# Edge keys written into the scatter ring by GpSimd, instead of loaded from DRAM

### What does this kernel compute?

```python
edge_index = jnp.stack([src, dst])
x = x + _L0_gnn_ref(_layernorm(x, axis=-1), edge_index, ...)
x = x + _L0_ffn_ref(_layernorm(x, axis=-1)[None], ...)[0]
x = x + _L1_gnn_ref(_layernorm(x, axis=-1), edge_index, edge_attr_256, ...)
x = x + _L1_ffn_ref(_layernorm(x, axis=-1)[None], ...)[0]
x = x + _L2_gnn_ref(_layernorm(x, axis=-1), edge_attr_20, ..., edge_index)
...

def _L1_gnn_ref(x, edge_index, edge_attr, Wq, bq, Wk, bk, Wv, bv, We, Ws, bs):
    ...
    e = (edge_attr @ We).reshape(-1, H, C)
    k_j = k[src] + e
    v_j = v[src] + e
    q_i = q[dst]
    alpha = jnp.sum(q_i * k_j, axis=-1) / jnp.sqrt(jnp.float32(C))
    ...                                          # softmax over the edges of one dst
    out = jax.ops.segment_sum(v_j * alpha[:, :, None], dst, num_segments=n)

def _L2_gnn_ref(x, rbf, Wf1, bf1, Wf2, bf2, Wu1, ..., ei):
    row, col = (ei[0], ei[1])                    # src, dst
    filt = jax.nn.silu(rbf @ Wf1 + bf1) @ Wf2 + bf2
    msg = x[col] * filt
    agg = jax.ops.segment_sum(msg, row, num_segments=x.shape[0])
    ...
```

### What was edited?

The keys stay on the chip as floats (`keys_f`, cast once by VectorE in the place stage). Before the eight scatters of an item, GpSimd copies the two keys of each row from `keys_f` into the ring. The load of an item is then of attributes alone. For the narrow table it goes to a buffer of its own (`taken`), where the eight rows of a partition are contiguous on both sides, and GpSimd copies it into the ring too. The wide ring holds four items instead of two; to make room, some buffers of the place stage share memory. The pair tables, their stores and their loads are gone.

```diff
 class RowScatter:
-    RING, TILES_AN_ITEM = 2, 8
+    TILES_AN_ITEM = 8
...
+        self.joined = ctx.enter_context(core.nc.semaphore(f"{name}_rows_joined"))
...
     def open(self, core, ctx, name):
         self.row = ctx.enter_context(core.nc.sbuf_tensor(name, [P, self.RING, self.TILES_AN_ITEM, self.width + 2], F32))
+        if self.narrow:
+            self.taken = ctx.enter_context(core.nc.sbuf_tensor(name + "_taken", [P, self.RING, self.TILES_AN_ITEM, self.width], F32))
...
         if j >= self.RING:
             sp.wait_ge(self.scattered[k], j // self.RING * self.TILES_AN_ITEM * 16)
-        sp.dma_start(self.row[:, k, :, 0:self.width], of(self.attributes)).then_inc(self.loaded[k], 16)
-        sp.dma_start(self.row[:, k, :, self.width:], of(self.pairs)).then_inc(self.loaded[k], 16)
+        sp.dma_start(self.taken[:, k] if self.narrow else self.row[:, k, :, 0:self.width], of(self.edges)).then_inc(self.loaded[k], 16)
 
     def scatter(self, pool, j):
         k = j % self.RING
-        pool.wait_ge(self.loaded[k], (j // self.RING + 1) * 32)
+        pool.wait_ge(self.loaded[k], (j // self.RING + 1) * 16)
+        at = slice(j * self.TILES_AN_ITEM, (j + 1) * self.TILES_AN_ITEM)
+        if self.narrow:
+            self.nc.gpsimd.tensor_copy(self.row[:, k, :, 0:self.width], self.taken[:, k]).then_inc(self.joined, 1)
+        self.nc.gpsimd.tensor_copy(self.row[:, k, :, self.width:], self.keys[:, :, at].rearrange("p e t -> p t e")).then_inc(self.joined, 1)
+        pool.wait_ge(self.joined, (j + 1) * (2 if self.narrow else 1))
         for t in range(self.TILES_AN_ITEM):
...
 def place_stage(...):
-        begin_hi, begin_lo = st.sb("begin_hi", [P, G, 2, W], FP16), st.sb("begin_lo", [P, G, 2, W], FP16)
+        begin_hi, begin_lo = (bits[:].rearrange("p n j u b -> p (n j u b)").bitcast(FP16)[:, k * G * 2 * W:(k + 1) * G * 2 * W].rearrange("p (g s a) -> p g s a", s=2, a=W)
+                              for k in range(2))
...
-        hit = st.sb("hit", [P, 2, 2, 8, W])
+        hit = hi_hot
...
-                sp.wait_ge(paired, 4)
-                for s in range(2):
-                    sp.dma_start(pair_rows[s].rearrange("(c p t) e -> p c (t e)", p=P, t=CT),
-                                 pairs[:, s].rearrange("p (c t) e -> p c (t e)", t=CT)).then_inc(pairs_stored, 16)
-                sp.wait_ge(pairs_stored, 32)
...
-                act.wait_ge(split_done, 1)
                 act.wait_ge(loaded, 48)
-                for s in range(2):
-                    for e in range(2):
-                        nc.scalar.copy(pairs[:, s, :, e], raw[:, (s + e) % 2, :]).then_inc(paired, 1)
...
                 ch.link(nc.vector.tensor_copy(split[:], cut))
+                ch.add(nc.vector.tensor_copy(keys_f[:], raw[:]))
...
-        dst_rows = RowScatter(core, ctx, "dst", by_dst, a["edge_attr_256"], pair_rows[0], place[:, 0])
-        src_rows = RowScatter(core, ctx, "src", by_src, a["edge_attr_20"], pair_rows[1], place[:, 1])
+        dst_rows = RowScatter(core, ctx, "dst", 4, by_dst, a["edge_attr_256"], keys_f, place[:, 0])
+        src_rows = RowScatter(core, ctx, "src", 2, by_src, a["edge_attr_20"], keys_f[:, ::-1], place[:, 1])
```

More of the change, by code:

```diff
@@ L962, with __init__ @@
 class RowScatter:
-    RING, TILES_AN_ITEM = 2, 8
-    def __init__(self, core, ctx, name, table, attributes, pairs, place):
-        self.nc, self.table, self.attributes, self.pairs, self.place = core.nc, table, attributes, pairs, place
-        self.width, self.row = attributes.shape[1], None
+    TILES_AN_ITEM = 8
+    def __init__(self, core, ctx, name, ring, table, edges, keys, place):
+        self.RING = ring
+        self.nc, self.table, self.edges, self.keys, self.place = core.nc, table, edges, keys, place
+        self.width, self.narrow = edges.shape[1], edges.shape[1] < P
         self.loaded = [ctx.enter_context(core.nc.semaphore(f"{name}_rows_loaded{k}")) for k in range(self.RING)]
+        self.joined = ctx.enter_context(core.nc.semaphore(f"{name}_rows_joined"))
         self.scattered = [ctx.enter_context(core.nc.semaphore(f"{name}_rows_scattered{k}")) for k in range(self.RING)]
@@ L1012, in load @@
             if j == 0:
-                for k in range(RowScatter.RING):
+                for k in range(self.rows.RING):
                     self.rows.load(sp, k)
-            self.rows.load(sp, j + RowScatter.RING)
+            self.rows.load(sp, j + self.rows.RING)
     def scatter(self, pool):
@@ L1023, in finish, with place_stage @@
         assert self.last == self.rows.items
-        for k in range(RowScatter.RING):
-            pool.wait_ge(self.rows.scattered[k], self.rows.items // RowScatter.RING * RowScatter.TILES_AN_ITEM * 16)
-def place_stage(core, x, consts, keys, base, count, place, pair_rows, share):
+        for k in range(self.rows.RING):
+            pool.wait_ge(self.rows.scattered[k], self.rows.items // self.rows.RING * RowScatter.TILES_AN_ITEM * 16)
+def place_stage(core, x, consts, keys, base, count, place, keys_f, share):
     G, W, HB = ETILES // 8, TILES, 200
@@ L1035, in place_stage @@
     BIT = 128.0
-    row = share.rows.row
     with Stage(core, "place") as st:
@@ L1060, in place_stage @@
         scratch = begin[:].rearrange("p g a -> p (g a)").bitcast(I32)
-        pairs = row[:, 0].rearrange("p t d -> p (t d)")[:, 0:4 * ETILES].rearrange("p (s n e) -> p s n e", s=2, e=2)
-        names = ("loaded", "chain", "split_done", "cleared", "paired", "pairs_stored", "bits_made", "bits_turned", "bits_copied", "lo_made", "hi_made",
+        names = ("loaded", "chain", "split_done", "cleared", "bits_made", "bits_turned", "bits_copied", "lo_made", "hi_made",
                  "counted", "kept", "compared", "marked", "ranked0", "summed", "based", "begun")
-        (loaded, chain, split_done, cleared, paired, pairs_stored, bits_made, bits_turned, bits_copied, lo_made, hi_made,
+        (loaded, chain, split_done, cleared, bits_made, bits_turned, bits_copied, lo_made, hi_made,
          counted, kept, compared, marked, ranked0, summed, based, begun) = map(st.sem, names)
@@ L1300, in _ @@
                                                     counts[g // (G // 2)][:, g % (G // 2), :, 7, :], ALU.add))
-                flat = lambda v: v[:].rearrange("p g s a -> p (g s a)")
+                flat = lambda v: v.rearrange("p g s a -> p (g s a)")
                 whole = begin[:].rearrange("p g a -> p (g a)")
@@ L2721, in gnn_ffn_kernel @@
         place = ctx.enter_context(nc.sbuf_tensor("place", [P, 2, ETILES], I32))
+        keys_f = sb("keys_f", [P, 2, ETILES])
         by_dst, by_src = dram("by_dst", (EPAD, D + 2)), dram("by_src", (EPAD, a["edge_attr_20"].shape[1] + 2))
-        pair_rows = [dram("pairs_dst", (EPAD, 2)), dram("pairs_src", (EPAD, 2))]
         partial, carry = dram("partial", (EPAD, ROW)), dram("carry", (ETILES, ROW - 1))
         partial_f, carry_f = dram("partial_f", (EPAD, D + 1)), dram("carry_f", (ETILES, D))
-        dst_rows = RowScatter(core, ctx, "dst", by_dst, a["edge_attr_256"], pair_rows[0], place[:, 0])
-        src_rows = RowScatter(core, ctx, "src", by_src, a["edge_attr_20"], pair_rows[1], place[:, 1])
+        dst_rows = RowScatter(core, ctx, "dst", 4, by_dst, a["edge_attr_256"], keys_f, place[:, 0])
+        src_rows = RowScatter(core, ctx, "src", 2, by_src, a["edge_attr_20"], keys_f[:, ::-1], place[:, 1])
         with ExitStack() as rows_on_chip:
             dst_rows.open(core, rows_on_chip, "dst_row")
-            place_stage(core, a["x"], a["consts"], (a["dst"], a["src"]), base, count, place, pair_rows, dst_rows.share(14))
+            place_stage(core, a["x"], a["consts"], (a["dst"], a["src"]), base, count, place, keys_f, dst_rows.share(14))
             with ExitStack() as own:
```

### Where does the old version spend its time?

One profiled execution on the slowest core, in us unless ns is written; L12 is line 12 of the kernel. 1 busy time (PEld: TensorE's weight loads), 2 busy tenths in 40 slices (PEclk: granted clock), 3 DMA queues, 4 the chain that ended last, 5 costly groups with the idle time before them and its releaser, 6 DMA issues. The chain is left out here.

```text
span 6119.1 us, 77495 instructions
## 1 busy us (share of the span) xinstructions
PE 4417.1 (72%) x22360; PEld 3322.9 (54%) x22360; DVE 2831.6 (46%) x6161; ACT 1767.2 (29%) x4410; POOL 2846.4 (47%) x2755
## 2 busy tenths in 40 slices
PE   6796087777777672599789999734999648773187
PEld 5553066655656561366567777623777536662154
DVE  8766363466666663200155555415111425553722
ACT  4453022022222220111144554411333213331112
POOL 0153576577777773677554454330000067774000
PEclk6556588888888886699899999975999867786577
DMA  1163276677878772211245455311000046674000
GB/s 27 33 184 95 53 211 176 214 240 234 251 236 248 236 235 84 45 18 18 38 113 133 128 138 133 104 47 42 1 0 0 25 120 192 195 199 135 19 0 21
DMA packets 712804, 706.93 MB, mean 116 GB/s; under 512 B 307218, under 2 KB 626237, under 8 KB 712093
## 3 DMA queue, kind: packets, MB, share of 16 engines
q0 software_dynamic: 137392, 358.26, 20.2%
q1 hardware_dynamic: 408614, 172.36, 11.8%
q10 hardware_dynamic: 166630, 174.25, 9.2%
HBM read 446.81 MB, written 257.84 MB: 115 GB/s over the span
## 5 line engine op out<-in xcount | busy, mean ns | idle before, releaser
L993 POOL DMA_INDIRECT by_dst<-dst_row,place x416 | 410.4, 987 | 563.9 <-DVEq L1334 269.8
L2068 POOL DMA_INDIRECT fl_far<-x_table,fl_index x416 | 414.9, 997 | 462.5 <-DVEq L2234 337.8
L1514 PE MATMUL ps<-a_w,a_edge_t 128*128 128x256 f32 x1664 | 466.3, 431 | 103.1 <-DVE a_far L1642 103.1
L1769 POOL DMA_INDIRECT a_far<-src_table,a_index x416 | 460.2, 1106 | 132.0 <-issue 123.8
L1487 POOL DMA_INDIRECT xn_sb<-q_table,a_index x416 | 442.3, 1063 | 168.6 <-issue 116.2
L1487 POOL DMA_INDIRECT a_far<-kv_table,a_index x416 | 448.2, 1077 | 126.8 <-issue 120.1
L993 POOL DMA_INDIRECT by_src<-src_row,place x416 | 407.6, 980 | 178.8 <-issue 129.1
L2126 PE MATMUL ps<-fl_w,fl_hid 128*128 128x256 f32 x1664 | 477.6, 410 | 0.0
L1642 DVE TENSOR_TENSOR a_far<-ps,a_far 128x1024 f32<-128x1024 f32 x208 | 253.7, 1221 | 412.3 <-DMA a_far<-kv_table,a_index 397.1
L1514 PEld LDWEIGHTS ps<-a_w,a_edge_t 128*128 128x128 f32 x1664 | 347.5, 220 | 160.2 <-issue 108.3
L1994 POOL DMA_INDIRECT starts_opening<-dst_table,starts_key_i x4 | 4.3, 1066 | 866.5 <-DMA starts<-starts_zero 865.6
(11 more groups left out here) (445 smaller groups left out, 10451.0 us busy)
## 6 DMA issues: line engine op xcount, KB each, us to landing
partial<-a_out ACTq DMA_DIRECT2D x208, 546.0 KB
a_edge<-by_dst SPq DMA_DIRECT2D x104, 516.0 KB, 5.1
partial_f<-fl_out ACTq DMA_DIRECT2D x26, 2056.0 KB, 10.2
dst_row<-in_edge_attr SPq DMA_DIRECT2D x52, 1024.0 KB
f_w<-in_L_ffn_W SPq DMA_DIRECT2D x4, 2048.0 KB, 11.2
by_dst<-dst_row,place POOLq DMA_INDIRECT x416
xn_sb<-q_table,a_index POOLq DMA_INDIRECT x416
a_far<-kv_table,a_index POOLq DMA_INDIRECT x416
```

Source lines behind the costliest of these rows:

```text
L993: self.nc.gpsimd.indirect_dma_start(out=self.table, out_offset=bass.IndirectOffsetOnAxis(ap=self.place[:, n:n + 1], axis=0), in_=self.row[ ...
L1514: last = nc.tensor.matmul(ps[:, PROJ[v], t * D:(t + 1) * D], edge_t[:, v, t, k, :], w_sb[:, k, :], start=(k == 0), stop=(k == KD - 1))
L1769: gathered[b].count(nc.gpsimd.indirect_dma_start(out=far[:, b, u, :], out_offset=None, in_=src_table, in_offset=bass.IndirectOffsetOnAxis( ...
L2068: gathered[q].count(nc.gpsimd.indirect_dma_start(out=far[:, q, t, :], out_offset=None, in_=table, in_offset=bass.IndirectOffsetOnAxis(ap=i ...
```

### What were the times without the change?

| | |
|---|---|
| median of 3 runs | 6108.26 us (6100.62 to 6127.89) |
| profiled execution, its own time | 6121.05 us |
| span of its profile | 6119.1 us |
| PE busy | 4417.1 us (72%) |
| DVE busy | 2831.6 us (46%) |
| ACT busy | 1767.2 us (29%) |
| POOL busy | 2846.4 us (47%) |
| DMA queue q1, by which SyncE loads | 408614 packets, 172.36 MB, 11.8% of 16 engines |
| DMA packets under 512 B | 307218 of 712804 |
| mean granted TensorE clock | 0.805 of full speed |

### What was predicted before the run?

It took the kernel as stages with barriers, bounded by no one engine, a scatter counting only where it finishes last. Terms 1 + 6 + 2 - 6 = 3 us on 6108 gave no change: 6112 us, from 6090 to 6145.

### Did it help?

The kernel now needs 0.62% more time.

The changed kernel takes 6152.22 us (median of 10 runs, 6144.97 to 6160.96) against 6114.91 us for the kernel before in the same rounds (10 runs, 6100.62 to 6127.89): ratio 1.0062, interval 1.0050 to 1.0074. It is slower by some 37 us, where no change was forecast with 6112 us and a range up to 6145. The profiled execution took 6146.51 us.

The account below looks back on a forecast made before the run.

Parts of the forecast that it names:

- the price of an item: Item of eight scatters, narrow table: GpSimd copies of 0.25 and 0.15 us plus a 0.1 us wait, 0.5 us in all.
- The slack: Expert stage: GpSimd's work ends at 2991.5, VectorE's last sum at 3010.0, so about 18 us of added work is hidden.
- The form of the sum: Expert stage: 48 items times 0.5 us is 24 us, against 18 us of slack, so the stage grows by some 6 us.
- The forecast's own rival, 6155 us: Expert stage: copies costing 1.3 us an item, as GpSimd pays to change, bring 62 - 18 = 44 us; slower had chance 0.18.
- The 1 and the 2 us that the sum had besides: Two terms of the forecast's sum 1 + 6 + 2 - 6 = 3 us, which it does not tie to named stages.
- VectorE's cast of the keys: Added work: one VectorE cast of 128x832, estimated at about 0.9 us.
- The norm stages: Five stages closed by SyncE's last load: two items add 0.5 to 1.0 us, lost issue returns 0.6; near zero or 1 us.
- The other stages with scatters: Stages with a scatter besides the expert and norm stages: 18 us of slack or more.
- What was to come back: Start of four stages: weights queued behind the loads land 1 to 3 us sooner, about 6 us back.

### Why the prediction of no change was wrong

The main cause: GpSimd's queue became the last thing in the expert stage. That stage scatters 48 items of the narrow table and went from 517.8 to 550.2 us; VectorE waited 39 us at its end. With the narrow table's keys loaded from DRAM as before and the rest of the change kept, the kernel took 6119.4 us beside 6117.3 us for the kernel before (ratio 1.0004, 0.9990 to 1.0018), against the ratio of 1.0062 of the whole change.

**The step that failed: the price of an item.** It was put at 0.5 us: two copies of 0.25 and 0.15 us and a wait of 0.1 us. It measured 0.96 us (11.17 us an item against 10.21). The copies were about right, 0.27 and 0.2 us. The wait was not: behind it GpSimd stood idle for 0.80 us before the first scatter. The copy's signal isn't what takes so long: the sequencer's register move for that scatter begins within 0.05 us of the copy's end. But from this move to the scatter's start are 0.76 us, and the engine idles through them; otherwise the sequencer works ahead and this time runs beneath earlier scatters. With the copies queued two scatters earlier, and so the wait long fulfilled, the gap behind the copies was 0.16 us, that at the head of an item the usual 0.30, an item took 10.55 instead of 11.17 us, and the kernel 6118.6 us. So of the 0.96 us that an item grew, 0.62 us is the place of the wait and 0.34 us the copies. Leaving out the copy of the attributes alone gave 6143.9 us, 11 us less in the stage.

**The slack was smaller, too.** It was read as 18 us, from GpSimd's last scatter to VectorE's last sum. But each engine closes a stage with a drain, whose row in the profile ends only after the engine's last work. The kernel before, the expert stage (count, duration, first and last start):

```profile
L501 POOLq DRAIN  x1: 15502/15502/15502, 2980.0 to 2980.0; - x1
```

The changed kernel:

```profile
L501 POOLq DRAIN  x1: 10351/10351/10351, 3030.2 to 3030.2; - x1
```

The drain is queued some scatters before the last and is over at 2980.0 + 15.5 = 2995.5 us, 4.0 us behind the end of the last scatter (2991.5); in the changed kernel at 3040.5 us, again 4.0 us behind (3036.5). By the Trainium skill (Perfetto Trace Analysis, DMA Instruction — SWDGE (GPSIMD)), the profiler's end of such an instruction is the end of descriptor generation and not of the movement of data. The trace agrees: a scatter's row is 0.97 us long, and it lands 2.2 us after its start. That is not all of the 4.0 us; the rest is not explained here. The true slack was 3010.0 - 2995.5 = 14.5 us. With the wide table alone changed, which leaves GpSimd's work in this stage as before, it was 13.0 us.

**The sum with the measured terms.** From the barrier before to the end of the drain GpSimd needed 2995.5 - 2493.5 = 502.0 us before and 3040.5 - 2491.5 = 549.0 us after, 47 us more, or 0.98 us for each of 48 items. The rows of single items account for 46 of the 47 (48 times 0.96). 47 less 14.5 is 32.5 us; the stage grew by 32.4. The form of the sum was right, work of GpSimd less the slack of the stage; with 0.5 and 18 it gave 6. The forecast's own rival, 6155 us, came close to the 6152 measured, in part by luck. It had the place right, but a cost of 1.3 us an item and a slack of 18 us, both too high, so that it put 44 us on a stage that grew by 32. And its reason, that GpSimd pays to change between copies and scatters, is refuted by the 0.16 us between a copy and a scatter with no wait between. The 1 and the 2 us that the sum had besides are not assigned in the forecast; the five norm stages came to 2.9 us together, and VectorE's cast of the keys took 0.6 us where 0.9 was estimated. The forecast also counts eleven stages with scatters where there are ten; nothing hangs on it.

**The norm stages: small, as forecast, but one for another reason.** The five were put near zero or 1 us each, since SyncE's last load closes such a stage and not the last scatter. The three beside the wide table grew by 0.1, 0.5 and 0.5 us, the two beside the narrow one by 0.2 and 1.6 us. In the first, SyncE was indeed the last before (its drain ends at 544.3 us, GpSimd's at 543.8); in the changed kernel GpSimd is, by 0.1 us. The one behind the expert stage, which grew by 1.6 us, has no such load: GpSimd closed it before and after, and so its longer items show there.

**Another stage came near its limit.** The other stages with scatters were said to have 18 us of slack or more. In the L0 feed-forward, with 21 items of the wide table, GpSimd's drain ended 17.5 us before VectorE's; in the changed kernel it ended only 3.7 us before:

```profile
L364 POOLq DRAIN  x1: 12109/12109/12109, 995.5 to 995.5; - x1
...
L364 DVEq DRAIN  x1: 10/10/10, 1011.3 to 1011.3; - x1
```

That stage stayed free (244.1 us before, 243.5 after), but 4 us more work on GpSimd would have made it the last there as well.

**What was to come back: too high.** Weights that land 1 to 3 us sooner in four stages were to give 6 us. In the expert stage TensorE's first wait for them fell from 25.7 to 24.6 us; the other three stages that start behind such loads were shorter by 1.5, 0.6 and 0.3 us as wholes. By the start of the expert stage the changed kernel was 2.0 us ahead in the profiled executions, but the kernels with the wide table alone and with the keys alone copied, which also load fewer keys, were 5.3 and 6.8 us behind there, so this gain isn't told from noise. The 161,440 packets fewer, and the loads of the narrow table that land in 1.9 us instead of 2.8, served a transfer that nothing waited for in the expert stage.

**What stays open.** The medians differ by 37 us; the expert stage and the norm stage behind it explain 34 of it. Single stages that no change touches differ by more between profiled executions (the attention of layer 3 took 623 us in the kernel before, 611 in the changed one, and 616, 611 and 608 in the three others), so the rest isn't assigned. For the same reason the two profiled executions are only 25.6 us apart.

### What carries over to other kernels?

Before background work is moved onto the engine that issues it, count that engine's time for the whole stage, up to its drain, and set it beside the stage's slack: here one extra microsecond in each of 48 items met 14.5 us. Place a wait on an engine's own result well behind the instruction that makes it, with other work between, since a wait at the point of use also keeps the engine's sequencer from working ahead, 0.76 us from the move to the start of the scatter here; moving the copies two scatters forward took 30 us out of the stage with the same work. Fewer and larger packets are worth nothing where the load isn't waited for.

### What did the runs show of the hardware?

- A small copy on GpSimd is cheap: 128x16 in 0.21 us and 128x160 in 0.34 us, or 0.9 ns for each further element of a partition. The Trainium skill (GPSIMD Engine Reference, 4.1 Engine selection) calls one-input operations on this engine roughly line-rate beside VectorE. The trace agrees in part: VectorE's one-input reductions took 0.56 us for 128x400 and 0.99 us for 128x800, 1.07 ns an element, but its copies within SBUF took 0.17 us for 128x16 and 0.49 us for 128x640, 0.52 ns an element, so that GpSimd's copy is slower than those by a factor of about 1.7.
- GpSimd goes from a copy to an indirect DMA in 0.16 us if no wait stands between, and in 0.80 us behind a wait for the copy.
- GpSimd's sequencer works ahead of the engine: its last register move in the expert stage starts 6 us before the scatter that it belongs to. Behind a wait, 0.76 us pass from the move to the start of the scatter.
- GpSimd's drain ends later than its last indirect DMA by the profile, and by how much depends on the stage: 4.0 us in the expert stage, 1.9 us in the norm stage behind it, 4.7 us in the L0 feed-forward before the change and 6.0 us after. What sets it isn't shown.
